# Projections of 256 columns as seven half-size products, and sums of magnitudes on ScalarE

## The chip, the cores and the metric

One Trainium2 chip, all 8 cores. Each core computes one sequence of the batch of 8 (2048 tokens of 1024 features) with the same program and its own copy of the weights; the cores exchange nothing. The metric is the device time in microseconds (us) of the slowest core.

## What is computed

One layer: a layer norm, two attention parts one after the other (global causal over a latent of 256, then local with a window of 256; 16 heads, 4 key heads), and a gated feed-forward part with weights rounded to -1, 0, 1 by their mean magnitude. All of it up to the feed-forward part is in f32.

```python
xn = layernorm(x)
s = xn + global_latent_attn(rmsnorm(xn), g_wq, g_kv_down, g_k_up, g_v_up, g_wo)
s = s + local_gqa_attn(rmsnorm(s), l_wq, l_wk, l_wv, l_wo)
# weights:     scale = 1 / clip(mean(|w|), 1e-5); clip(round(w * scale), -1, 1) / scale
# activations: scale = 127 / clip(max(|x|), 1e-5); round(x * scale) / scale
g = silu(bitlinear(silu(bitlinear(xn, w_gate)) * bitlinear(xn, w_up), w_down))
out = x + s * g
```

## The kernel before

The 2048 tokens go in four tiles t of 512. The first part of the program runs eight stages n = 0 to 7: n = 2t is tile t in the global layer ("layer 0"), n = 2t + 1 the same tile in the local one ("layer 1"). After them comes the feed-forward part for all tiles (rounded values in f16, weights in fp8).

A stage has input projections, attention and output projections. Features lie on the partitions, tokens on the columns. A projection step makes 256 features for 512 tokens: 2 halves of 128 features times 8 blocks of the inner dimension, so 16 f32 matmuls with 512 columns (L572, outputs L655). The trace shows each f32 matmul as two passes, so a step is 32 passes. Layer 0 has five such input steps (the latent and four of queries, Q0 to Q3), a short step for keys out of the latent (L579) and V out of it (L593, 256 columns). Layer 1 has five (keys, Q0 to Q3) and V with 256 columns out of the normed tile. Every stage has four output steps ("wo"), added to the tile by VectorE (L792, or L807 into P). In all 4 x (5 + 4 + 5 + 4) = 72 full steps, the 1280 + 1024 passes of L572 and L655.

Each key or query step feeds a "chain" (CHAINS, L185, sets the order): ScalarE copies and squares it (L866, L872), VectorE rotates it ("rope", L732 to L745), TensorE sums squares within heads ("ss", L605), ScalarE takes the inverse root (L877, L881), VectorE multiplies (L751), and SyncE moves the result by eight small DMAs into K or QA (L527, L528). The chains share two buffers rot[0], rot[1]: the rope of chain c waits until chain c - 2 has been moved away (wait_moved, L469). The first scores of a pair of heads wait in the same way for the keys and their queries.

The weights of a stage come in ten slices of 1 MB through a ring of three (load_slice, L487): slice w may be loaded when the step that used slice w - 3 is done.

The order of the work is one list, EVENTS, written out by events() (L188). Every engine runs through the same list and issues what it has for each event, strictly in this order. PSUM has three slots of two banks that the steps, the score units and the denominators take in turn (the fourth column of an event), and two banks for sums of P times V, which "ss" shares.

The feed-forward weights are read twice from HBM in pieces of 128 x 1024 through two buffers wf, placed among the other work by weigh() and PIECES: 96 pieces for the sums of magnitudes (VectorE, L1130), then, from the middle of n = 4, 96 pieces that VectorE rounds to fp8 (L1138, L1140). The next load into a buffer is issued by SyncE when the piece in it is done (L983 on). PIECES puts three pieces behind each output step of n = 0, 2, 4, 6.

## Time and profile before

| | |
|---|---|
| time, median of 3 runs | 2662.92 us (2661.61 to 3104.35) |
| the profiled execution | 2664.3 us, of which the span of the slowest core is 2662.5 us |
| spans of the eight cores | 2656.7 to 2662.5 us |
| mean granted TensorE clock of the cores | 0.991 to 0.994 |
| TensorE matmul busy | 2591.2 us, 97% |
| VectorE busy | 1701.7 us, 64% |
| ScalarE busy | 869.7 us, 33% |
| GpSimd busy | 44.0 us, 2% |

The profile is one execution, seen on the slowest core. Engines are PE (TensorE matmuls), PEld (its weight loads, which run beside matmuls), DVE (VectorE), ACT (ScalarE), POOL (GpSimd), SP (SyncE, which only issues DMAs). A q behind the name (SPq) is the engine's instruction queue. L12 is line 12 of the kernel. A matmul's end is modelled, so a step is timed from its start to the next start, as the chain of waits does. The granted clock is 1.00 where TensorE runs at 2.4 GHz and 0.50 where it runs at 1.2 GHz.

### The profile page before, as it was taken

How to read it: one execution, taken by the hardware profiler on the slowest of the kernel's cores; microseconds unless marked ns; L12 is line 12 of the kernel's file. 1: busy time of each engine (PE TensorE's matmuls, PEld its weight loads, DVE VectorE, ACT ScalarE, POOL GpSimd, SP SyncE). 2: the span in 40 equal slices, each digit the busy share in tenths (PEclk: the TensorE clock that was granted, in tenths of full speed). 3: DMA queues.
4: the chain of work that ended last, by engine and by line, in shares of the span. 5: the costliest groups of instructions: out<-in, count | busy, mean ns of one | idle time of the engine just before them, and what ended most of it. 6: DMA issues, size and time to landing. Idle time of an engine off the chain costs nothing.

```text
span 2662.5 us, 32160 instructions; the slowest of 8 cores (2656.7 to 2662.5 us)
## 1 busy us (share of the span) xinstructions
PE 2591.2 (97%) x10176; PEld 1153.6 (43%) x10176; DVE 1701.7 (64%) x1984; ACT 869.7 (33%) x1031; POOL 44.0 (2%) x85
## 2 busy tenths in 40 slices
PE   6999999999999999999999999999999999999997
PEld 2445444334554433345544333354544444444443
DVE  4654664783475478746845888664646887767663
ACT  2431331461152155411611655313413231322300
POOL 0000000000000000000000000000000000000001
PEclk8999999999999999999999999999999999999999
DMA  5435635434444543356354322364242224435134
GB/s 189 127 97 174 181 96 177 122 88 144 158 141 129 161 121 78 94 149 181 115 159 145 100 83 86 93 190 128 66 149 78 95 74 144 134 111 166 56 104 133
DMA packets 96610, 333.91 MB, mean 125 GB/s; under 512 B 14400, under 2 KB 27328, under 8 KB 83648
## 3 DMA queue, kind: packets, MB, share of 16 engines
q1 hardware_dynamic: 83904, 289.46, 36.5%
q0 software_dynamic: 11536, 41.95, 4.6%
q8 instruction: 87, 1.43, 0.2%
q14 instruction: 75, 0.61, 0.1%
q10 hardware_dynamic: 1008, 0.47, 0.1%
HBM read 273.10 MB, written 37.75 MB: 117 GB/s over the span
## 4 chain that ended last, share of the span: by engine, by line
PE 87%; DVE 5%; DVEq 3%; issue 2%; DMA 1%; ACT 1%; SPq 0%; ACTq 0%; POOL 0%; POOLq 0%
PE ps L572 19%; PE ps L655 15%; PE ps L1055 15%; PE ps L618 12%; PE ps L638 11%; PE ps L1077 7%; PE ps L593 3%; PE ps L646 2%; PE ps L605 1%; DVEq L1201 1%; DVE acc_t L773 1%; DMA wf<-wgu 1%; PE ps L579 1%; DVEq L1139 0%; PE ps L1042 0%
## 5 line engine op out<-in xcount | busy, mean ns | idle before, releaser
L572 PE MATMUL ps<-X,wring 128*128 128x512 f32 x1280 | 559.8, 596 | 11.0 <-ACT X L849 8.8
L889 ACT ACTIVATE P<-ps,consts 128x1024 f32<-128x1024 f32 (+1 forms) x448 | 399.1, 944 | 174.9 <-PE ps L618 144.2
L1055 PE MATMUL ps<-z,gu 128*128 128x512 f16 x2048 | 446.0, 380 | 4.2 <-DVE prod L1196 4.1
L655 PE MATMUL ps<-QA,wring 128*128 128x512 f32 x1024 | 447.1, 598 | 0.0
L618 PE MATMUL ps<-QA,K 64*128 64x512 f32 (+3 forms) x1984 | 374.0, 498 | 11.7 <-ACT P L889 11.7
L572 PEld LDWEIGHTS ps<-X,wring 128*128 128x128 f32 x1280 | 243.6, 191 | 319.8 <-issue 319.8
L638 PE MATMUL ps<-P,V 128*64 128x512 f32 (+3 forms) x1984 | 359.6, 488 | 4.5 <-DVE QA L784 2.7
L773 DVE TENSOR_TENSOR acc_t<-acc_t,P 128x1024 f32<-128x1024 f32 (+2 forms) x320 | 303.0, 947 | 12.5 <-DVE acc_t L773 0.9
L1055 PEld LDWEIGHTS ps<-z,gu 128*128 128x128 fp8e4 x2048 | 200.5, 98 | 248.7 <-issue 10.6
L655 PEld LDWEIGHTS ps<-QA,wring 128*128 128x128 f32 x1024 | 195.6, 192 | 251.5 <-issue 251.5
L618 PEld LDWEIGHTS ps<-QA,K 64*128 64x128 f32 x1984 | 168.7, 186 | 227.7 <-issue 217.6
L638 PEld LDWEIGHTS ps<-P,V 128*64 128x64 f32 x1984 | 123.0, 136 | 216.5 <-issue 196.2
L732 DVE TENSOR_TENSOR rot<-qr,cs_t 128x1024 f32<-128x1024 f32 x40 | 49.0, 1225 | 227.5 <-ACT qr L866 187.7
L866 ACT ACTIVATE qr<-ps 128x1024 f32<-128x1024 f32 x40 | 40.9, 1023 | 467.4 <-PE ps L572 450.3
L1077 PE MATMUL ps<-z,dnw 128*128 128x512 f16 x768 | 167.2, 379 | 0.0
L760 DVE TENSOR_TENSOR P<-P,tb_masks 128x256 f32<-128x256 f32 (+1 forms) x256 | 134.2, 535 | 24.2 <-ACT P L889 23.6
L1130 DVE TENSOR_REDUCE wabs<-wf 128x1 f32<-128x1024 f32 x96 | 114.6, 1212 | 30.1 <-DMA wf<-wgu 12.9
L1188 DVE TENSOR_TENSOR gt<-ps,tg 128x1024 f32<-128x1024 f32 x64 | 78.3, 1224 | 79.1 <-PE ps L1055 73.8
L1140 DVE SCALAR_TENSOR_TENSOR wq<-wf,mw,wneg 128x1024 fp8e4<-128x1024 f32 x96 | 123.3, 1285 | 7.2
L1237 ACT ACTIVATE ab<-prod 128x1024 f32<-128x1024 f32 x64 | 67.6, 1057 | 181.1 <-DVE prod L1196 142.7
L1077 PEld LDWEIGHTS ps<-z,dnw 128*128 128x128 fp8e4 x768 | 75.1, 98 | 90.9 <-issue 1.7
L1241 ACT ACTIVATE gt<-gt 128x1024 f32<-128x1024 f32 x64 | 67.7, 1057 | 125.5 <-DVE gt L1188 125.5
(128 smaller groups left out, 1771.2 us busy)
## 6 DMA issues: line engine op xcount, KB each, us to landing
wring<-wsl SPq DMA_DIRECT2D x80, 1024.0 KB, 8.1
wf<-wgu SPq DMA_DIRECT2D x128, 512.0 KB, 5.1
wf<-wdn SPq DMA_DIRECT2D x64, 512.0 KB, 4.5
gu<-qgu SPq DMA_DIRECT2D x64, 512.0 KB, 3.3
QA<-rot SPq DMA_DIRECT2D x256, 64.0 KB, 2.0
dnw<-qdn SPq DMA_DIRECT2D x16, 1024.0 KB, 5.2
X<-xL SPq DMA_DIRECT2D x16, 512.0 KB, 11.9
xn_scr<-X POOLq DMA_DIRECT2D x16, 512.0 KB, 4.4
```

What stands on the lines that cost most here:

```text
L572: mm = e.matmul(bank(k, u, b), ws[:, kc * 256 + b * 128:kc * 256 + b * 128 + 128], wx[:, kc * TW:(kc + 1) * TW], start=kc == 0, stop=kc == ...
L593: mm = e.matmul(out, lhs, rhs, start=kc == 0 and a % 2 == 0, stop=kc == nk - 1, skip_group_check=True)
L618: mm = e.matmul(bank(k, u, h)[:, q0:q0 + N], kt, q, start=True, stop=True)
L638: mm = e.matmul(acc_bank(k, i.p % 2)[64 * h:64 * h + 64, q0:q0 + N], v, p_of(k, i)[:, h * TW + q0:h * TW + q0 + N], start=i.opens and x == ...
L655: mm = e.matmul(bank(k, u, b), ws[:, kc * 256 + b * 128:kc * 256 + b * 128 + 128], k.QA[:, kc * TW:(kc + 1) * TW], start=kc == 0, stop=kc ...
L760: e.tensor_tensor(v, v, masks(k, i), ALU.mult).then_inc(m["mk"], 1)
L773: op = e.tensor_tensor(out, out, blocks(p_of(k, second))[:, :, bs, :], ALU.add)
L889: e.activation(queries(p_of(k, i), i), queries(slot(k, u), i), AF.Exp, bias=c_[:, 0:1], scale=0.125).then_inc(m["free%d" % (u % 3)], 1)
L1055: mm = e.matmul(bank(k, u, b), k.gu[:, o:o + 128], z[:, kc * TW:(kc + 1) * TW], start=kc == 0, stop=kc == NC - 1)
L1077: return e.matmul(out, k.dnw[:, o:o + 128], z2_of(k, n)[:, kc * TW:(kc + 1) * TW], start=kc == 0, stop=kc == 31)
L1130: e.reduce_sum(k.wabs[:, i:i + 1], wf, AX.X, apply_absolute_value=True).then_inc(m["wpd"], 1)
L1140: e.scalar_tensor_tensor(k.wq8[:, (i % 2) * 1024:(i % 2) * 1024 + 1024], wf, k.mw[:, 3 + mat:4 + mat], k.wneg[:, :], ALU.is_gt, ALU.subtra ...
```

## The change

It has two parts. **Seven products.** Each of the 72 full steps becomes a group of seven products P1 to P7. The inner dimension (1024) is cut into two halves of 512, the features into 2 x 128 and the tokens into 2 x 256, and a seven-product scheme replaces the eight half-size products. A product is four matmuls 128 x 128 with 256 columns (eight passes). It needs sums of weight blocks (s1 to s4, four operations of 128 x 512 per group, on GpSimd, in the buffer of the attention sums acc), sums of token blocks (t1 to t4, eight operations of 128 x 512 on VectorE, once for the inputs and once for the outputs of a stage), three copies of partial sums out of PSUM on ScalarE (snaps) and four additions of 256 columns on VectorE (more for outputs). Two groups run interleaved: P1 to P7 of a group stand in every second place, those of the next group between them. Small steps (V, K0, statistics, row scales) leave the three PSUM slots and take the two banks of the P-times-V sums ("aux").

In layer 0 the key chain moves from the second place to the third (K_LATE); V_SLICE says where the slice for keys and V stands in the ring. The hooks say behind which product of which group a chain's parts come. **Sums on ScalarE.** The 96 pieces of magnitudes are an Abs with an accumulated output on ScalarE; the three means become one. The rounding stays on VectorE. The places of all pieces are new.

The core of the diff (lines of plain renaming left out):

```diff
-CHAINS = (("Q0", "K", "Q1", "Q2", "Q3"), ("K", "Q0", "Q1", "Q2", "Q3"))
+CHAINS = (("Q0", "Q1", "K", "Q2", "Q3"), ("K", "Q0", "Q1", "Q2", "Q3"))
+K_LATE = 2
+LAST_CHAIN = ((2, 2, 3, 4), (1, 2, 3, 4))
...
+PRODUCTS = ("P1", "P5", "P6", "P2", "P7", "P3", "P4")
+GROUPS = [(("lat", "Q0", "Q1", "Q2", "Q3"), ("K", "Q0", "Q1", "Q2", "Q3"))[n % 2] + ("wo0", "wo1", "wo2", "wo3")
+          for n in range(2 * NT)]
+GROUP_SLICE = ((0, 1, 2, 4, 5, 6, 7, 8, 9), (0, 1, 2, 3, 4, 6, 7, 8, 9))
+V_SLICE = (3, 5)
...
+def order_of_groups(gs):
+    at = [(7 * q + 2 * c, g, c) for q, g in enumerate(gs) for c in range(7)]
+    at = [(3 if (g, c) == (gs[1], P1) else 7 if (g, c) == (gs[1], P5) else s, g, c) for s, g, c in at]
+    return sorted(at)
...
+    moved = {(a, P1): 2, (a, P5): 4, (b, P1): 6, (b, P5): 7, (a, P6): 8, (a, P2): 9, (b, P6): 10, (a, P7): 11,
+             (a, P3): 12, (c, P1): 13, (a, P4): 14, (b, P2): 15, (b, P7): 16}
...
+            yield "pp", n, (g, c), None
...
+            if g + 1 < 18 * NT and j != 4 and c in (P5, P6, P7, P3):
+                yield "sw", n, (g + 1, {P5: 0, P6: 1, P7: 2, P3: 3}[c]), None
+            if c == P4:
+                yield "ldw", n, 10 * n + GROUP_SLICE[n % 2][j] + 3, None
...
+    def chain(hooks, n, g, c, at):
+        hooks.setdefault((g, P4), []).append(("pf", n, c))
+        for r, key in enumerate(at):
+            hooks.setdefault(key, []).append(("rope", n, (c, r)))
...
+        for j in range(5):
+            if j > 1 or not layer:
+                add((g + j, P3), ("weigh", gap))
+            if j and gap:
+                add((g + j, P6), ("weigh", 1))
...
+            add((g + 1, P2), ("latf", n, 0))
+            chain(hooks, n, g + 1, 0, ((g + 2, P2), (g + 3, P1), (g + 2, P7)))
+            add((g + 3, P6), ("ss", n, 0))
+            chain(hooks, n, g + 2, 1, ((g + 3, P2), (g + 4, P1), (g + 3, P7)))
+            add((g + 2, P4), ("K0", n, 0))
+            add((g + 3, P7), ("pf", n, 2))
+            add((g + 4, P5), ("rope", n, (2, 0)))
+            add((g + 3, P3), ("rope", n, (2, 1)), ("rope", n, (2, 2)))
+            add((g + 4, P6), ("ss", n, 1))
+            chain(hooks, n, g + 3, 3, ((g + 4, P2), (g + 4, P7), (g + 4, P7)))
+            hooks[(g + 4, P7)] = [("rope", n, (3, 1)), ("ss", n, 2), ("V", n, 0), ("rope", n, (3, 2))]
+            chain(hooks, n, g + 4, 4, ((g + 4, P4),) * 3)
...
+            add((g, P7), ("st", n, 0))
+            chain(hooks, n, g, 0, ((g + 1, P2), (g + 1, P7), (g + 2, P5)))
+            add((g + 2, P6), ("ss", n, 0))
+            chain(hooks, n, g + 1, 1, ((g + 2, P2), (g + 3, P1), (g + 2, P7)))
+            add((g + 3, P6), ("ss", n, 1))
+            chain(hooks, n, g + 2, 2, ((g + 3, P2), (g + 4, P1), (g + 3, P7)))
+            add((g + 4, P6), ("ss", n, 2))
+            chain(hooks, n, g + 3, 3, ((g + 4, P2), (g + 4, P7), (g + 4, P7)))
+            hooks[(g + 4, P7)] = [("rope", n, (3, 1)), ("V", n, 0), ("rope", n, (3, 2)), ("weigh", 2 * gap)]
...
+            add((g + j, P4), ("wo", n, j))
+            add((g + j, P6), ("weigh", (out + 1) // 2))
+            add((g + j, P3), ("weigh", out // 2))
...
+            add((g + 1, P3), ("lnst", t + 1, 0), ("lnx", t + 1, 0), ("lnv", t + 1, 0), ("lnw", t + 1, 0))
+            add((g + 2, P6), ("lnx", t + 1, 1))
...
+            add((g + 2, P2), ("qt", 0, 0))
+            add((g + 3, P6), ("qb", 0, 0))
+            add((g + 3, P7), *[("qz", 0, a) for a in range(4)])
+            add((g + 3, P3), *[("lgu", 0, a) for a in range(4)])
...
+    if what == "ldw" and 3 <= i < 20 * NT:
+        load_slice(e, k, i)
...
-            wait_moved(e, k, 5 * n + 1 + i.p // 2)
+            wait_moved(e, k, 5 * n + LAST_CHAIN[layer][i.p // 2])
...
+    if c == 0:
+        e.wait_ge(m["wl%d" % (w % 3)], 16 * (w // 3 + 1))
+        if g in LAST_USES:
+            for u in LAST_USES[g]:
+                wait_free(e, k, u)
+        if g > 2:
+            e.wait_ge(m["cx"], g - 2)
...
+    elif p == "P6":
+        e.wait_ge(m["sw"], WEIGHT_SUM[(g, 1)])
+        e.wait_ge(m["sa"], g + 1)
+        if first:
+            e.wait_ge(m["tx"], phase + 6)
+        lhs, rhs = sum_blocks(k, n, out, 1, 1)
+    elif p == "P2":
+        if g:
+            e.wait_ge(m["cc"], READ[(g - 1, P3)])
...
+    elif p == "P3":
+        e.wait_ge(m["sw"], WEIGHT_SUM[(g, 3)])
+        e.wait_ge(m["cc"], READ[(g, P2)])
...
+        mm = e.matmul(dst, lhs[a], rhs[a], start=a == 0 and p in ("P1", "P5", "P2", "P3"), stop=a == 3,
+                      skip_group_check=True)
+    mm.then_inc(m["pr"], 1)
...
+def vector_rope(e, k, n, i, part):
+    m, c, cs = k.sem, 5 * n + i, k.cs
+    o = k.rot[c % 2]
+    sqs = k.sqs[:, (c % 2) * TW:(c % 2 + 1) * TW]
+    own = n % 2 == 0 and i == K_LATE
+    src = raw(k, n, i)
+    q = ring_unit(k, units_until(n) + 4) if own else src
+    e.drain()
+    if part == 0:
+        wait_copied(e, k, n, i)
+        if c >= 2:
+            wait_moved(e, k, c - 2)
+        e.wait_ge(m["cs"], 16 * (n + 1))
+        if own:
+            e.wait_ge(m["sq"], c + 1)
...
+        e.tensor_tensor(quarter(o, 0, 0), half_y(k, g), snaps(k, n, out, 0), ALU.add).then_inc(m["cc"], 1)
...
+        e.activation(snaps(k, n, out, i), half_x(k, g), AF.Copy).then_inc(m[("sa", "sb", "sc")[i]], 1)
...
+        e.tensor_tensor(s1, A21, A22, ALU.add).then_inc(m["sw"], 1)
+    if c == 1:
+        e.drain()
+        e.tensor_tensor(s2, s1, A11, ALU.subtract).then_inc(m["sw"], 1)
+    if c == 2:
+        e.tensor_tensor(s3, A11, A21, ALU.subtract).then_inc(m["sw"], 1)
+    if c == 3:
+        e.drain()
+        e.tensor_tensor(s4, A12, s2, ALU.subtract).then_inc(m["sw"], 1)
...
-            e.reduce_sum(k.wabs[:, i:i + 1], wf, AX.X, apply_absolute_value=True).then_inc(m["wpd"], 1)
...
+        e.activation(wf, wf, AF.Abs, accum_out=k.wabs[:, i:i + 1]).then_inc(m["wpd"], 1)
...

```

## Rows read from the trace of the kernel before

**Rows 1.** The page: busy time, and the chain that ended last, by engine.

```profile
PE 2591.2 (97%) x10176; PEld 1153.6 (43%) x10176; DVE 1701.7 (64%) x1984; ACT 869.7 (33%) x1031; POOL 44.0 (2%) x85
...
PE 87%; DVE 5%; DVEq 3%; issue 2%; DMA 1%; ACT 1%; SPq 0%; ACTq 0%; POOL 0%; POOLq 0%
```

**Rows 2.** The chain of waits: start us, us, what, xcount.

```profile
413.97 27.46 PE ps L572 x64
441.44 3.43 PE ps L579 x8
444.87 3.45 PE ps L593 x16
...
1211.52 13.81 PE ps L593 x64
1225.33 0.86 PE ps L605 x2
```

**Rows 3.** Groups by shape: busy us, mean ns of one | idle before, releasers.

```profile
L1140 DVE SCALAR_TENSOR_TENSOR wq<-wf,mw,wneg 128x1024 fp8e4<-128x1024 f32 x96 | 123.3, 1285 | 7.2
...
L1130 DVE TENSOR_REDUCE wabs<-wf 128x1 f32<-128x1024 f32 x96 | 114.6, 1212 | 30.1 <-DMA wf<-wgu 12.9 <-DMA wf<-wdn 12.1 <-ACT rot L909 5.1
...
L1138 DVE TENSOR_SCALAR wneg<-wf,mw 128x1024 bf16<-128x1024 f32 x96 | 71.8, 748 | 38.0 <-DMA wf<-wgu 18.9 <-DMA wf<-wdn 12.8 <-ACT rot L909 5.4
...
L751 DVE TENSOR_TENSOR rot<-rot,rn_t 128x1024 f32<-128x1024 f32 x40 | 49.0, 1225 | 5.1 <-ACT rn_t L881 1.1 <-issue 0.4
...
L593 PEld LDWEIGHTS ps<-wring,X 128*128 128x128 f32 x256 | 48.6, 190 | 8.3 <-issue 1.9
...
L738 DVE TENSOR_TENSOR sqs_t<-sq_t 128x512 f32<-128x512 f32 x36 | 24.6, 684 | 0.0
...
L877 ACT ACTIVATE lq<-ps 128x512 f32<-128x512 f32 x40 | 23.9, 597 | 54.2 <-PE ps L605 51.3
...
L773 DVE TENSOR_TENSOR acc_t<-acc_t,P 128x256 f32<-128x256 f32 x48 | 20.3, 422 | 3.5 <-DVE acc_t L773 0.9
...
L1237 ACT ACTIVATE ab<-xnf 128x1024 f32<-128x1024 f32 x16 | 16.9, 1056 | 17.9 <-DVE am_t L1157 16.9
```

**Rows 4.** Stage window, n=4 outputs: us, PE, PEld, DVE, ACT, POOL, clock, DMA, GB/s.

```profile
1124.00:1187.00 63.00, 60.97 (x140) 26.34 (x138) 25.94 (x25) 8.95 (x14) 0.00 (x0) 0.99 0.58 149
```

**Rows 5.** The page's DMA issues: count, KB each, median us to landing.

```profile
wring<-wsl SPq DMA_DIRECT2D x80, 1024.0 KB, 8.1
...
QA<-rot SPq DMA_DIRECT2D x256, 64.0 KB, 2.0
```

**Rows 6.** DMA issues of 60 to 70 us: a slice load alone.

```profile
wring<-wsl SPq DMA_DIRECT2D x1, 1024.0 KB, 5.2
```

**Rows 7.** The chain of waits where eight issues move one head chain.

```profile
1248.69 1.23 DVE rot L751
...
1249.98 0.52 SPq L527
...
1254.26 2.58 DMA QA<-rot
```

**Rows 8.** VectorE's timeline, outputs of n=4: start us, us, operation [idle, releaser].

```profile
1151.24 0.75 DVE L1138 TENSOR_SCALAR wneg<-wf,mw 128x1024 bf16<-128x1024 f32 x1 [4.43 <-DMA wf<-wgu]
```

**Rows 9.** Timeline of PE ahead of the outputs of n=6.

```profile
1699.67 1.98 PE L646 MATMUL ps<-acc_t,tb_ones 128*64 128x512 f32 x4 [3.12 <-DVE acc_t L773]
```

**Rows 10.** Window of PE after that wait: us, busy, clock, DMA, GB/s.

```profile
1700.00:1705.00 5.00, 5.00 (x8) 0.50 0.96 312
```

**Rows 11.** VectorE's timeline: the layer-norm statistics of a next tile.

```profile
387.34 0.69 DVE L689 TENSOR_TENSOR sqs_t<-ps,lq 128x512 f32<-128x512 f32 x1 [0.61 <-ACT lq L830]
...
394.47 0.43 DVE L697 TENSOR_SCALAR cb<-sqs_t 128x512 f32<-128x512 f32 x1
```

**Rows 12.** VectorE's timeline: the rounding that the feed-forward part waits for.

```profile
1949.96 1.23 DVE L1178 TENSOR_TENSOR xnf<-xnf,sx 128x1024 f32<-128x1024 f32 x1
...
1956.98 0.69 DVE L1180 TENSOR_SCALAR z<-xnf 128x1024 f16<-128x1024 f32 x1
```

More of the change, by code:

```diff
@@ L237, in events @@
             yield "lxf", 0, 0, None
+        yield "ldw", n, 10 * n + V_SLICE[layer] + 3, None
+        SLOTS.begin((0, 1, 2))
+        for a in range(3):
+            GROUPS_AHEAD[len(SLOTS.of) + a] = 9 * n + 5
         u = UNITS[n]
@@ new lines, in events @@
+                yield "den", n, x, use()
+        yield "sw", n, (9 * n + 5, 2), None
+        yield "sw", n, (9 * n + 5, 3), None
+        LAST_USES[9 * n + 5] = tuple(SLOTS.last)
+        hooks = {}
+        outputs(hooks, n)
+        gs = list(range(9 * n + 5, 9 * n + 9))
+        if n == 2 * NT - 1:
+            yield from run(order_of_groups(gs), hooks)
+            break
+        inputs(hooks, n + 1)
+        gs += list(range(9 * n + 9, 9 * n + 14))
+        yield from run(order_across(gs, *gs[4:7]), hooks)
@@ L296, in events @@
+    SLOTS.begin((0, 1, 2))
+    for a in range(3):
+        GROUPS_AHEAD[len(SLOTS.of) + a] = 18 * NT
     for t in range(NT):
@@ new lines, in aux_uses, with wait_aux, aux_after @@
+def aux_uses():
+    tab, sums = {}, 0
+    for what, n, i, _ in EVENTS:
+        if what == "ss":
+            sums += 1
+            tab[("ss", n, i)] = sum(1 for key in tab if key[0] != "ss")
+        if what in AUX_NAMES:
+            tab[(what, n)] = (sum(1 for key in tab if key[0] != "ss"), sums)
+    return tab
+AUX = aux_uses()
+def wait_aux(e, k, what, n):
+    e.wait_ge(k.sem["axf"], AUX[(what, n)][0] + 1)
+def aux_after(what, n):
+    if what == "lnst":
+        return 2 * n
+    return n if what in ("st", "K0", "V") else NT if what == "wmean" else 2 * NT
@@ new lines, in wait_aux_free, with counts_of, product @@
+def wait_aux_free(e, k, what, n):
+    c, sums = AUX[(what, n)]
+    if c:
+        e.wait_ge(k.sem["axd"], c)
+    if sums:
+        e.wait_ge(k.sem["lss"], sums)
+def counts_of(what):
+    keys = [i for kind, _, i, _ in EVENTS if kind == what]
+    return {key: c + 1 for c, key in enumerate(keys)}
+PRODUCT = counts_of("pp")
+READ = {key: c + 1 for c, key in enumerate(key for key in PRODUCT if key[1] in (P6, P2, P7, P3))}
+WEIGHT_SUM = counts_of("sw")
+def product(g, c):
+    return PRODUCT[(g, c)]
@@ new lines, in half_y, with half_w, quarter, ring_unit @@
+def half_y(k, g):
+    return k.ps[:, 5 * 512:5 * 512 + 256]
+def half_w(k, g):
+    return k.ps[:, 5 * 512 + 256:6 * 512]
+def quarter(ap, b, h):
+    return ap[:, b * 512 + h * 256:b * 512 + h * 256 + 256]
+def ring_unit(k, i):
+    return k.P[:, (i % RING) * 1024:(i % RING) * 1024 + 1024]
+def units_until(n):
+    return sum(len(UNITS[a]) for a in range(n))
+def t_sum(k, n, out, c):
+    if out:
+        return ring_unit(k, units_until(n + 1) + c)
+    return ring_unit(k, units_until(n) + (5, 0, 1, 2)[c])
@@ L476, in wait_free, with wait_groups @@
 def wait_free(e, k, u):
-    e.wait_ge(k.sem["free%d" % (u % 3)], u // 3 + 1)
+    e.wait_ge(k.sem["free%d" % slot_of(u)], SLOTS.nth[u] + 1)
+def wait_groups(e, k, u):
+    G, a = GROUPS_AHEAD[u], slot_of(u)
+    x = max(g for g in range(G) if g % 3 == a)
+    e.wait_ge(k.sem["cx"], x + 1)
+    if a == 2:
+        e.wait_ge(k.sem["cc"], READ[(G - 1, P3)])
+    else:
+        z = max(g for g in range(G) if g % 2 == a)
+        e.wait_ge(k.sem["cc"], READ[(z, P7)])
 def wslice(k, w):
@@ L662, in vector_attention, with sum_blocks @@
+def sum_blocks(k, n, out, a, b):
+    return ([w_sum(k, a)[:, c * 128:c * 128 + 128] for c in range(4)],
+            [t_sum(k, n, out, b)[:, c * 256:c * 256 + 256] for c in range(4)])
 def vector_attention(e, k, ev):
```

710 lines of the change are left out of this document (459 added, 251 removed), and 1 row of the table SEMS.

## The prediction

> **What bounds the kernel now.** I read the page's busy times first, then the chain of waits, then groups by shape, then timelines of the stages that the change rewrites. TensorE is busy 97% of the span and holds 87% of the chain that ended last; VectorE has 64%, ScalarE 33%, and GpSimd issues DMAs and little else [rows 1]. So a pass saved on TensorE is saved in time, as long as nobody makes TensorE wait. The second thing to see is how much room each step leaves to the others: two steps of 32 passes last 27.46 us, 13.73 us each [rows 2], and with three PSUM slots a late VectorE had more than a step of grace. In the output projections of n = 4 VectorE works 25.9 of 63 us and ScalarE 9.0 [rows 4].
>
> **What the change removes.** A pass with 512 columns costs 27.46/64 = 0.429 us, one with 256 columns and new weights each time 13.81/64 = 0.216 us [rows 2]. Weights do not bind that: a load takes 190 ns and lies under the pass before [rows 3]. A step was 32 x 0.429 = 13.73 us; a group is 56 x 0.216 = 12.09 us (a product 1.73 us). 72 groups save 72 x 1.64 = 118.5 us. This is the whole gain. The 96 sums of magnitudes leave VectorE (1.21 us each [rows 3]) for ScalarE (Abs 1.06 us; the accumulation has no row, I bound it between nothing and the 1.21 us it replaces). Neither engine sets the end there, so I cost this move at nothing. Its cover is that a copy of a partial sum is wanted three products (5.2 us) after its product; ScalarE waiting up to 4.4 us for a piece, as VectorE does now [rows 8], still fits, and without the cover the excess would fall on every group with three pieces (eight of them in n = 0 and 2).
>
> **What it adds, hidden.** Four additions of 256 columns per group, 0.42 us each (price of an addition from SBUF [rows 3]), eight token sums of 512 columns per half stage at 0.68 us: some 3 us per group on a VectorE with half its time free. The addition for P3 of one group is due two products (3.5 us) later, before P2 of the next; that slack replaces the step of grace. The weight sums on GpSimd have no row at all. From below they take nothing; from above they would bound the group at 12.09/4 = 3.0 us each. The nearest row is VectorE's 0.68 us for 512 columns. Each is due about six products (10 us) after its buffer is free, so in the sum I cost them at nothing and keep the rest for the range.
>
> **What it adds, on the path.** I wrote the places of the products of a stage side by side and looked, for each wait of TensorE, at what is between.
>
> *The ring of slices in layer 0.* The slice for keys and V stands fourth and is held from early on to the end of the inputs. So the slice of Q2 goes into the place of Q0's, is loaded when P4 of Q0 is done, and P1 of Q2 comes only one product later. A load takes 5.2 us alone [rows 6] and 8.1 in the median [rows 5]; here a half-size piece of the feed-forward weights is often beside it, so 6.2 less 1.73, a stall of 4.5 us (3.5 to 6.4). For Q3 the same with K0 (3.43 [rows 2]) and a product between: 1.5 us (0 to 3). Four stages: 18 + 6 = 24 us. Layer 1 has V's slice last and stays clear. V in layer 0 also waits for ScalarE to read the "ss" before it out of the same bank, 0.60 [rows 3] and hops, 0.75 us, 3 in all.
>
> *The key chain in layer 0.* The first scores now wait for chain 2. Its "ss" stands near the end, and its VectorE multiplication stands behind the rope of chain 3, which waits until chain 1 is moved, whose "ss" is only three products older. Counted from the end of Q3's P6: "ss" 0.86 [rows 2], two ScalarE operations of 0.6, the multiplication 1.23 [rows 3], with a piece ahead on ScalarE 4.3 us; eight issues and the landing, 1249.93 to 1256.84, 6.9 us [rows 7]; rope part 0 (1.23 + 0.68), an addition (0.42), part 1 (1.9) and the multiplication (1.23), with hops 5.8; another move of 6.9. That is 23.9 us. TensorE meanwhile has two "ss" (1.7), five products (8.7), V 3.45 [rows 2] and the 0.75, 14.6 us. Stall 9.3 us in n = 0 and 2 (8.5 without the piece). In n = 4 and 6 two rounding pieces (0.75 + 1.28 each [rows 3]) stand on VectorE in front of the first multiplication instead: 13 us. Sum 45 us. Before, this chain had a whole step behind it.
>
> *The clock.* After a wait of 3.12 us [rows 9] TensorE was granted 0.50 (1.2 GHz) for the next 5 us, 2.5 us lost [rows 10]. I take 1.5 us for each of the eight long waits above (0 to 2.5): 12 us.
>
> *Output heads.* P1 now waits until ScalarE has read the last denominator, 0.60 and hops, 0.8 us, eight times: 6.
>
> *The start.* P6 of the first group needs token sums that stand behind the last normed block and its scaling: 3 us.
>
> *Rounding pieces in the outputs of n = 4 and 6.* The three pieces of a group now stand within three products. VectorE's turn is 3 x 2.03, a wait for the third piece's load (4.43 in the row [rows 8]; 3.8 here, since one piece lies between), four additions 1.7, output sums 1.5, a sum of squares 1.23 and hops of 0.5: 14.8 us against 12.09. About 9 us per stage, 18.
>
> *Statistics of the next tile (n = 1, 3, 5).* VectorE's block of 7.6 us [rows 11] waits for 3.4 us of TensorE and is followed by another 2.5; P3 of the next output group needs an addition behind it: 15.5 us against 13.8 that TensorE has. 1.7, 1.7 and, with a piece, 3.7: 7 us.
>
> *The feed-forward start.* The four roundings last 7.7 us [rows 12]; a whole output step covered them, now two products (3.5 us) with the copy before: 5 us once.
>
> The stalls come to 24 + 3 + 45 + 12 + 6 + 3 + 18 + 7 + 5 = 123 us. 2664.3 - 118.5 + 123 = 2668.8 us for the profiled execution, whose time is 1.4 us above the median: 2667 us. The gain is real and given back, most of it in the inputs of layer 0, 84 us in four stages.
>
> **Rivals.** *The gain survives.* If the waits in the inputs of layer 0 are shorter than I count (the small moves overlap, the slice is there), the sum loses up to 84 us: 2583. For it: TensorE's queue has nothing else that must be slower. Against it: both follow from the order in the list, and the shortest rows still give 3.5 and 8.5 us, four times. With these shortest values, heads, start and feed-forward start alone, it is 2664.3 - 118.5 + 14 + 34 + 6 + 3 + 5 = 2608, less 1.4, 2606.
>
> *GpSimd holds VectorE up.* If a weight sum keeps VectorE's operations on two SBUF inputs waiting, at 0.68 us each a group gets 2.7 us of VectorE time more. It decides where VectorE already has no room: the outputs of n = 4 and 6, of n = 5, and the inputs of n = 5 and 6, 22 groups, 60 us: 2727. From there each late addition beyond two products (3.5 us) is a stall of TensorE. Against it: in the other 50 groups VectorE has 3 to 4 us free. The Trainium skill, "SBUF — State Buffer", section "Who interferes with whom", states that a VectorE instruction with two SBUF inputs and a GpSimd instruction that reads SBUF share a read port by an exclusive lock, so that the later one waits for the earlier to end. By that rule this rival holds, and the time would be 2727 rather than 2667; the trace of before has no GpSimd arithmetic that could bear it out.
>
> *ScalarE becomes late.* In n = 0 and 2 its pieces wait for loads; if the third blocks copies by 1 us more than the 5.2 us, eight groups lose 8 us. That stays inside the forecast.
>
> **How the numbers follow.** Two per cent (2610 to 2716) is about what a measurement of this kernel can tell from no change. The forecast case, gain and stalls cancel, has 0.58. The gain survives (below 2610): 0.20, though even the shortest rows hardly get there, as a wait that I misplaced would be worth 24 or 45 us. GpSimd or other late additions (above 2716): 0.22, since stalls I did not see can only add. The range runs from the shortest rows, 2606, to that rival, 2727.
>
> **What would show it.** Right, if the groups' passes of 256 columns stay at 0.216 us; if TensorE waits four times some 4 us for wring at a P1 and four times 9 to 13 us for K's move ahead of the first scores of layer 0, with the clock at 0.50 behind; if the inputs of layer 0 get longer than before and those of layer 1 about 8 us shorter; if VectorE waits for wf in the outputs of n = 4 and 6. The lock would show as VectorE operations of two SBUF inputs well above 0.68 us per 512 columns near GpSimd's sums. Wrong, if 256-column f32 passes of the products run slower than V's did, or if the first scores of layer 0 start at once.

## The result and the profile after

The changed kernel takes 2878.22 us in the median against 2663.52 us before: a ratio of 1.0798, 95% interval 1.0754 to 1.0843. It is slower by 8%, 211 us above the forecast and outside its range. (In some executions a whole die is granted about 0.81 of the clock for long stretches, in the kernel before too; where that touched an experiment I compare stretches without it, or the shortest span of a core in its runs with 2855.4 us for the changed kernel, from its profiled execution, and 2653 to 2658 us for the one before.) Another execution of the changed kernel had a shortest span of 2842.4 us, so a difference of two shortest spans is known to some 13 us.

The page of the kernel after, its slowest core: busy times, granted clock over the span, shares of the chain that ended last, and the slice loads. They answer to [rows 1] and [rows 5].

```profile
PE 2586.1 (90%) x11900; PEld 1533.6 (53%) x11900; DVE 1930.4 (67%) x2360; ACT 1024.5 (36%) x1439; POOL 456.5 (16%) x373
...
PEclk8899998788999989999999899998999999999999
...
PE 66%; DVE 11%; DVEq 9%; DMA 5%; issue 4%; ACT 2%; SPq 2%; POOL 0%; POOLq 0%; ACTq 0%
...
wring<-wsl SPq DMA_DIRECT2D x80, 1024.0 KB, 6.6
```

TensorE is busy 5 us less than before, though 118.5 us of passes are gone, and its share of the chain fell from 87% to 66%. What came into the chain is VectorE with its queue, 20% after 8%. For an account I take core 7, the core of [rows 1], whose span grew from 2662.5 to 2863.1 us, +200.6. Its busy line after:

```profile
PE 2569.0 (90%) x11900; PEld 1530.2 (53%) x11900; DVE 1930.2 (67%) x2360; ACT 1022.5 (36%) x1439; POOL 456.6 (16%) x373
```

TensorE idles 294.1 us after and 71.3 before: +222.8. Its busy time fell by 22.2 instead of 118.5, so the passes that are left took 96.3 us more, at a lower granted clock. 222.8 + 96.3 - 118.5 = 200.6. Nothing of it lies in the end: the outputs of n = 7 take 57.18 us (57.19 before) and the feed-forward part 687.56 (687.53). All of it lies before the outputs of n = 7, which begin at 2107.9 us instead of 1904.9. That start is the mark that I follow through the experiments.

Windows of core 7 of the kernel after: from:to, us, then busy time and count of PE, PEld, DVE, ACT, POOL, and granted clock, DMA share, GB/s. The first is the outputs of n = 1 with the inputs of n = 2, the second the outputs of n = 2 with the inputs of n = 3.

```profile
386.95:563.45 176.50, 137.22 (x542) 110.72 (x543) 88.59 (x111) 51.78 (x96) 51.70 (x43) 0.90 0.40 131
679.80:817.25 137.45, 132.51 (x585) 113.06 (x585) 73.52 (x96) 51.64 (x99) 47.66 (x34) 0.97 0.49 157
```

The same two stretches of the kernel before, core 7:

```profile
355.34:492.03 136.69, 136.69 (x328) 61.85 (x327) 67.32 (x67) 26.75 (x35) 4.25 (x8) 1.00 0.52 157
606.11:749.74 143.63, 143.63 (x370) 69.78 (x368) 59.49 (x59) 23.29 (x31) 0.00 (x0) 0.99 0.49 157
```

Nine groups should save 14.8 us of each. The second stretch keeps 6.2 of it; the first, where layer 0 has its inputs, loses 39.8 and falls to a clock of 0.90. What TensorE waits for on that core (waiting line, releaser: total us, times, longest):

```profile
PE ps L1005 <- DMA wring<-wsl: 57.1, 12, 8.1
PE ps L1005 <- DVE qr L1241: 51.0, 13, 9.5
PE ps L915 <- DMA K<-rot: 22.8, 4, 6.3
PE ps L1005 <- DVE P L1217: 14.8, 10, 3.4
PE ps L1005 <- ACT lat L1387: 14.5, 3, 5.9
PE ps L902 <- DVE P L1167: 14.0, 4, 4.5
```

The ring and the key chain, which I had forecast, are 80 us of it; the lines with DVE are additions that come late (L1167 is a multiplication of the rope), and I had forecast few of those. Why they come late, the groups by shape show (busy us, mean ns of one | idle before). The first line is an addition that took 684 ns before, like its neighbour in [rows 3].

```profile
L1171 DVE TENSOR_TENSOR sqs_t<-sqs_t,cb 128x512 f32<-128x512 f32 x36 | 34.2, 951 | 0.0
...
L1208 DVE TENSOR_TENSOR P<-X 128x512 f32<-128x512 f32 x16 | 20.3, 1308 | 0.0
...
L1440 POOL TENSOR_TENSOR acc_t<-wring,acc_t 128x512 f32<-128x512 f32 x72 | 105.8, 1469 | 70.1 <-PE ps L1005 64.3 <-issue 5.8
...
L1437 POOL TENSOR_TENSOR acc_t<-wring 128x512 f32<-128x512 f32 x72 | 101.0, 1403 | 168.0 <-PE ps L1005 124.4 <-PE ps L943 43.4
```

A weight sum on GpSimd takes 1.4 to 1.5 us, not VectorE's 0.68, and VectorE's additions of two SBUF operands are 1.4 to 1.9 times as long in these rows. One such meeting, in the timeline of core 7 (start us, us, engine, operation):

```profile
407.61 1.56 POOL L1435 TENSOR_TENSOR acc_t<-acc_t,wring 128x512 f32<-128x512 f32 x1 [0.46 <-PE ps L1005]
...
408.11 2.14 DVE L1029 TENSOR_TENSOR rot<-X 128x1024 f32<-128x1024 f32 x1
...
410.18 1.21 DVE L1041 TENSOR_TENSOR rot<-rot,sq_t 128x1024 f32<-128x1024 f32 x1
```

The addition of 1024 columns, for the next tile's layer norm, begins inside the sum, which ends at 409.17, and itself ends 1.08 us after that, close to the 1.21 us of the next one, which runs alone.

### The profile page after: what moved, and what is told of

The parts are those of the page before. It is cut to its first block, busy times and chain, and to the rows that moved or that the text cites. A ratio compares the mean times of both kernels' runs of the same rounds, so it can differ in the third digit from the quotient of the medians.

```text
span 2882.2 us, 39341 instructions; the slowest of 8 cores (2855.4 to 2882.2 us)
## 1 busy us (share of the span) xinstructions
PE 2586.1 (90%) x11900; PEld 1533.6 (53%) x11900; DVE 1930.4 (67%) x2360; ACT 1024.5 (36%) x1439; POOL 456.5 (16%) x373
## 4 chain that ended last, share of the span: by engine, by line
PE 66%; DVE 11%; DVEq 9%; DMA 5%; issue 4%; ACT 2%; SPq 2%; POOL 0%; POOLq 0%; ACTq 0%
PE ps L1005 18%; PE ps L1569 13%; PE ps L915 12%; PE ps L935 11%; PE ps L1591 6%; DVEq L1233 2%; PE ps L889 2%; DMA wring<-wsl 2%; PE ps L943 2%; DVE wq L1652 1%; DMA s_scr<-P 1%; DVEq L1651 1%; SPq L829 1%; DVEq L1713 1%; SPq L830 1%
## 5 line engine op out<-in xcount | busy, mean ns | idle before, releaser
L1005 PE MATMUL ps<-P,acc_t 128*128 128x256 f32 x1728 | 430.7, 401 | 52.4 <-DVE P L1217 18.6
L915 PE MATMUL ps<-QA,K 64*128 64x512 f32 (+3 forms) x1984 | 393.7, 520 | 35.7 <-DMA K<-rot 27.2
L1005 PEld LDWEIGHTS ps<-P,acc_t 128*128 128x128 f32 x1728 | 348.7, 203 | 116.9 <-issue 63.6
L1569 PEld LDWEIGHTS ps<-z,gu 128*128 128x128 fp8e4 x2048 | 200.6, 98 | 253.8 <-issue 16.5
L1432 POOL TENSOR_TENSOR acc_t<-wring 128x512 f32<-128x512 f32 x72 | 99.0, 1376 | 1317.3 <-PE ps L943 982.5
L1005 PE MATMUL ps<-X,wring 128*128 128x256 f32 x640 | 169.8, 415 | 67.0 <-DMA wring<-wsl 54.4
L1005 PEld LDWEIGHTS ps<-X,wring 128*128 128x128 f32 x640 | 133.0, 210 | 95.9 <-issue 75.5
L1387 ACT ACTIVATE rec_t<-ps 128x256 f32<-128x256 f32 x120 | 46.0, 384 | 362.5 <-PE ps L1005 321.9
L1652 DVE SCALAR_TENSOR_TENSOR wq<-wf,mw,wneg 128x1024 fp8e4<-128x1024 f32 x96 | 135.1, 1408 | 7.5 <-issue 0.4
L1005 PE MATMUL ps<-P,wring 128*128 128x256 f32 x576 | 139.9, 387 | 0.0
L1005 PE MATMUL ps<-QA,wring 128*128 128x256 f32 x512 | 124.5, 392 | 10.1 <-ACT lq L1356 7.5
L1753 ACT ACTIVATE ab<-prod 128x1024 f32<-128x1024 f32 x64 | 67.6, 1057 | 181.0 <-DVE prod L1708 142.6
L1437 POOL TENSOR_TENSOR acc_t<-wring 128x512 f32<-128x512 f32 x72 | 103.9, 1443 | 172.1 <-PE ps L1005 128.1
```

The lines of the kernel that those rows point to most:

```text
L915: mm = e.matmul(bank(k, u, h)[:, q0:q0 + N], kt, q, start=True, stop=True)
L1005: mm = e.matmul(dst, lhs[a], rhs[a], start=a == 0 and p in ("P1", "P5", "P2", "P3"), stop=a == 3, skip_group_check=True)
L1432: e.tensor_tensor(s1, A21, A22, ALU.add).then_inc(m["sw"], 1)
L1437: e.tensor_tensor(s3, A11, A21, ALU.subtract).then_inc(m["sw"], 1)
L1569: mm = e.matmul(bank(k, u, b), k.gu[:, o:o + 128], z[:, kc * TW:(kc + 1) * TW], start=kc == 0, stop=kc == NC - 1)
L1652: e.scalar_tensor_tensor(k.wq8[:, (i % 2) * 1024:(i % 2) * 1024 + 1024], wf, k.mw[:, 3 + mat:4 + mat], k.wneg[:, :], ALU.is_gt, ALU.subtra ...
```

## The experiments

My theory after the comparison: three causes and their sequel. GpSimd's sums lengthen VectorE's operations; the rounding pieces of the feed-forward weights no longer find room on VectorE; the ring and the key chain stall layer 0; and behind each stall the clock falls. The rivals: the sums are merely late for their products; the ring is only a matter of a queue; the move of the magnitudes to ScalarE costs something.

**GpSimd's sums taken away.** The products take plain blocks in the place of s1 to s4.

```diff
-        lhs, rhs = sum_blocks(k, n, out, 0, 0)
+        lhs, rhs = [A[:, 0, a, 1, :] for a in range(4)], sum_blocks(k, n, out, 0, 0)[1]
...
-        gpsimd_weight_sum(e, k, *i)
```

> The changed kernel without GpSimd's sums of weight blocks: the products take plain blocks of the slice instead, so the projections are not the reference's. Theory of the lock: VectorE's operations on two SBUF inputs return to 0.68 us for 512 columns and 1.23 for 1024, its busy time falls from 1930 to some 1800 us, and the time falls by 60 to 150 us to 2730 to 2820. Theory of the queues: VectorE's operations shorten the same way, but slices, copies of ScalarE and the key's move are as late as before, so the time falls by 10 to 30 us only, to 2850 to 2870.

The shortest span is 2771.6 us, 84 less than the 2855.4 and 71 less than the 2842.4 (the median, 2852, stands beside 2831 of the kernel before on that chip). Page, a group and the window of n = 2 and 3 of this kernel:

```profile
PE 2626.2 (92%) x11900; PEld 1567.1 (55%) x11900; DVE 1804.0 (63%) x2360; ACT 1025.4 (36%) x1439; POOL 43.8 (2%) x85
...
L1167 DVE TENSOR_TENSOR sqs_t<-sqs_t,cb 128x512 f32<-128x512 f32 x36 | 24.7, 685 | 0.0
...
675.52:804.08 128.56, 127.32 (x584) 110.14 (x584) 59.81 (x95) 51.71 (x99) 0.00 (x0) 1.00 0.51 168
```

VectorE's busy time falls by 126 us with the same 2360 instructions, its additions are back at 0.685 us, and the stretch of n = 2 and 3 reaches 128.56 us on core 3 (130.2 to 131.5 on five others): 143.63 - 15.07, the whole gain of nine groups. Late sums or long VectorE operations? The next kernel lets GpSimd add and leaves the sums unread.

```diff
-        e.wait_ge(m["sw"], WEIGHT_SUM[(g, 0)])
...
     else:
+        e.wait_ge(m["sw"], WEIGHT_SUM[(g, 3)])
         e.wait_ge(m["sc"], g + 1)
```

> The kernel without sums of weights in its products, but with GpSimd still making them: no product reads them, and TensorE looks only once per group, at P4, that they are done. If the lock is their cost, VectorE's operations are as long as in the changed kernel (busy some 1930 us, 512 columns at 0.95 to 1.1 us near a sum) and the output projections of n = 7 begin at 2085 to 2120, as there. If it was TensorE's waiting for late sums, VectorE's lengthening is harmless and they begin near the 2040 of the kernel without sums.

It takes 2880.1 us (before on that chip 2665.1), as long as the changed kernel, and VectorE is as long busy as there:

```profile
PE 2586.8 (90%) x11900; PEld 1533.2 (53%) x11900; DVE 1933.2 (67%) x2360; ACT 1023.1 (36%) x1439; POOL 454.0 (16%) x373
```

So it is for the most part not that products wait for their sums (TensorE waits for POOL 5.3 us in all on core 7 of the changed kernel). The outputs of n = 7 begin at 2081 to 2103 us on six cores of this kernel, where cores 6 and 7 of the changed kernel have 2100 and 2108, so some 10 us may be that. The rest is VectorE: ScalarE's busy time is the same in all three kernels, 1023 to 1025 us. The sums hurt through VectorE.

**The sums of magnitudes alone.** The kernel before, with the Abs on ScalarE and nothing else.

```diff
-            e.reduce_sum(k.wabs[:, i:i + 1], wf, AX.X, apply_absolute_value=True).then_inc(m["wpd"], 1)
+        e.activation(wf, wf, AF.Abs, accum_out=k.wabs[:, i:i + 1]).then_inc(m["wpd"], 1)
```

> The kernel before with one part of the change alone: the sums of magnitudes of the feed-forward weights are accumulated by ScalarE. Both theories put the loss into the interleaved products, so 2655 to 2670. If ScalarE's Abs (1.05 and 0.19 us) holds up its copies and exponentials, 2670 to 2700.

Shortest span 2657.3 against 2655.6 us: it costs nothing, and gives nothing, as VectorE did not bind. ScalarE's timeline of the changed kernel shows the price, an Abs and a second instruction that reads the accumulator:

```profile
434.35 1.04 ACT L1744 ACTIVATE wf<-wf 128x1024 f32<-128x1024 f32 x1
...
435.30 0.19 ACT L1744 ACTIVATION_READ_ACCUMULATOR wf<-wf 128x1 f32 x1
```

**The pieces moved out of the way.** All 192 pieces in one block in the outputs of n = 7, so that nothing before that mark has a piece in it.

```diff
-PIECES = ((1, 4, 3), (1, 0, 2), (1, 16, 3), (1, 0, 2), (1, 18, 3), (1, 0, 1), (1, 27, 3), (1, 0, 0))
+PIECES = ((0, 0, 0),) * 8
...
+            add((g + 1, P3), ("weigh", 96), ("weigh", 200))
```

> The changed kernel with all 96 sums of magnitudes and all 96 roundings of the feed-forward weights moved out of the eight stages, into one block in the last stage's output projections; the block lengthens the end by some hundreds of us, so the time is read up to the start of the output projections of n = 7, 2108 us in the changed kernel and 1905 in the one before. If the pieces make VectorE and ScalarE late for the products and keep slice loads waiting on SP's queue, this falls by 60 to 90 us, to 2020 to 2050, and the idle time of TensorE in the outputs of n = 4 and 6 from 20 us to under 8. If GpSimd's lock alone makes them late, by less than 30 us.

The mark comes at 1986 us, 122 earlier, well beyond what I expected. At the start of the outputs of n = 3, where no piece has been rounded, it is 858.4 against 877.6, 19 us; so some 103 us belong to the rest, where VectorE rounds. The outputs of n = 4 with the inputs of n = 5 fall from 162.47 us to

```profile
1198.38:1332.02 133.64, 129.83 (x584) 111.09 (x584) 75.83 (x96) 30.27 (x57) 47.36 (x34) 0.99 0.25 79
```

VectorE's 115.5 us in that stretch of the changed kernel became 75.8. TensorE waited there for VectorE 19.9 us (L1241 13.5, L1217 3.4, L1171 3.0) and for slices only 1.6, so it is the work on the pieces and not their loads. Is it their crowding (three pieces behind one product) or their sum? The changed kernel with one piece at a time in n = 4 and 6, and more of them under the attention:

```diff
-PIECES = (..., (1, 18, 3), (1, 0, 1), (1, 27, 3), (1, 0, 0))
+PIECES = (..., (1, 26, 1), (1, 0, 1), (1, 36, 1), (1, 0, 1))
```

> The changed kernel with the roundings spread otherwise: one instead of three pieces per group in the output projections of n = 4 and 6, the 16 others in the attention of n = 4 and 6. If it is the clump of three roundings and the wait for the third one's load that makes VectorE late, the stages behind (162 and 159 us in the changed kernel) fall to 140 to 148, and the attention of n = 4 and 6 grows by under 5 us each: 25 to 35 us less in all. If any rounding beside the products costs its time, they fall in proportion, by 12 of 25 pieces, to 148 to 152.

The mark comes at 2071 us, 37 less. The two stretches gain 19.9 (142.6) and 21.3 us (138.0), the two attentions give back 3.3 and 2.9. So a third of the price of the pieces comes back by placing them otherwise. Number and crowding changed together here; that the two stretches fell below the 148 to 152 us of a price in proportion to the number speaks for the crowding.

**Both, then the ring, then the keys.** Each kernel keeps the edits of the one before it: sums and pieces away; then the slices of Q2 and Q3 loaded in 64 of 2048 columns; then the keys of layer 0 moved to a place that nobody reads, with constants as keys.

```diff
+    if w >= 3 and w % 20 in (4, 5):
+        e.dma_start(out=wslice(k, w)[:, 0:64], in_=k.wsl[w % 20][:, 0:64]).then_inc(k.sem["wl%d" % (w % 3)], 16)
...
+        if name == "K" and layer == 0:
+            kb, a, wd = k.kd, 0, TW
...
-LAST_CHAIN = ((2, 2, 3, 4), (1, 2, 3, 4))
+LAST_CHAIN = ((1, 1, 3, 4), (1, 2, 3, 4))
```

> The same without GpSimd's sums of weight blocks too (plain blocks stand in for them, so the projections are not the reference's). If lock and pieces are separate costs they add up: 84 us of the sums and what the run above shows, 1950 to 1980 at the start of the output projections of n = 7. If both act through the same thing, a VectorE without room, the two together give little more than the larger one, 1990 to 2025.

> The same, and the slices of Q2 and Q3 in layer 0 are loaded in 64 of 2048 columns only (the rest of the place keeps older weights), so that their P1 hardly waits. If the ring is a cost of its own, its four pairs of waits of some 4 to 7 us and the half clock behind them go: 30 to 60 us less than the run above. If the stage is bound by the key's chain, as in the run with the loads on ScalarE's queue, the first scores wait that much longer and it is within 15 us of the run above.

> The same, and the move of layer 0's new keys goes to a place that no scores read (K0 holds a constant), so the first scores no longer wait for it. If the key's chain is what bounds the inputs of layer 0, each first wait of 6 to 13 us goes, with the half clock behind: 40 to 70 us less than the run above, and the start of the output projections of n = 7 comes at 1830 to 1880, below the 1905 of the kernel before: the gain of the products is then seen. If something else is left, it stays above 1905.

The window of the outputs of n = 1 with the inputs of n = 2, first without sums and pieces:

```profile
379.13:540.25 161.12, 130.78 (x543) 107.62 (x543) 75.44 (x111) 34.24 (x62) 4.23 (x8) 0.92 0.27 92
```

then with the short loads:

```profile
367.94:515.16 147.22, 126.98 (x542) 104.51 (x543) 75.43 (x111) 34.31 (x62) 4.23 (x8) 0.96 0.26 87
```

then with the keys elsewhere:

```profile
349.49:490.14 140.65, 128.58 (x543) 105.93 (x543) 72.83 (x108) 32.83 (x60) 4.24 (x8) 0.95 0.25 87
```

Each window is of one core; two cores of one run differ by some 4 us. 176.50, 161.12, 147.22, 140.65: of the 39.8 us that this stretch lost, sums and pieces are 15.4, the ring 13.9, the keys 6.6. It still stands 18.7 us above the 121.9 (136.69 - 14.8) that nine groups would give. What TensorE waits for in that last window:

```profile
PE ps L1007 <- ACT lat L1389: 4.2, 1, 4.2
PE ps L1007 <- DMA wring<-wsl: 3.9, 2, 3.7
PE ps L906 <- DVE P L1169: 1.7, 1, 1.7
PE ps L1007 <- DVE QA L1138: 1.3, 1, 1.3
```

On core 2, whose window this is, the mark comes at 1899.2 us, below the 1904.9 of the kernel before, although two later stretches ran at a granted clock of 0.86: with the four causes away the gain of the products begins to show. Without sums and pieces alone it came at 1933 and 1944 us on two cores, earlier than the 1950 that I had expected at best, so these two nearly add up.

**Ring and keys alone,** out of the changed kernel:

> The changed kernel, sums and pieces kept, with the two waits of layer 0's inputs taken away alone: the slices of Q2 and Q3 are loaded in 64 of 2048 columns, and the new keys are moved to a place that no scores read (K0 holds a constant). If these are costs of their own, each stage with inputs of layer 0 loses the 15 to 20 us that they took from the kernels without sums and pieces, and the output projections of n = 7 begin 60 to 80 us earlier, at 2030 to 2050 where the changed kernel has 2108. If VectorE and ScalarE are late there anyway, less than 35 us.

Shortest span 2800.9 us, 54 less (41 less than the 2842.4; median 2823.2 beside 2665.1 of the kernel before); the mark comes at 2057, 51 earlier where I expected 60 to 80. The costs don't add up in any order: one wait hides behind the next.

**The ring as a queue.** In the changed kernel SyncE issues the slice of Q3 behind eight moves. Timeline of core 7, PE and SyncE's queue:

```profile
91.21 1.89 PE L1005 MATMUL ps<-P,wring 128*128 128x256 f32 x8
...
94.93 0.59 SPq L829 DMA_DIRECT2D QA<-rot  x1
...
99.27 0.57 SPq L830 DMA_DIRECT2D QA<-rot  x1
99.95 0.51 SPq L793 DMA_DIRECT2D wring<-wsl  x1
```

The product that held the place ends at 93.1 us, the load is issued 6.9 us later, behind eight moves of which the first and the last are shown. So I let ScalarE issue the slices.

```diff
 def scalar_attention(e, k, ev):
...
+    if what == "ldw" and 3 <= i < 20 * NT:
+        load_slice(e, k, i)
```

> The changed kernel, with the loads of the weight slices issued from ScalarE's queue in place of SP's, where they stand behind refills that wait for a sum of magnitudes and behind eight moves of a key or query. Theory of the queues (TensorE waits mostly for things that stand behind others in an in-order queue, and each such wait is paid again as a clock of 0.50): the waits of TensorE for wring, 54 us before, fall under 25 us (Q2's stays, as its place comes free only one product ahead), and the time falls by 40 to 60 us to 2820 to 2840. Theory of the lock (GpSimd's sums lengthen VectorE's operations, and VectorE is late for TensorE): the waits for wring shrink but others take their place, 2865 to 2885.

The waits of TensorE in this kernel:

```profile
PE ps L913 <- DMA K<-rot: 48.7, 4, 13.5
...
PE ps L1003 <- DMA wring<-wsl: 27.2, 7, 6.1
```

On core 2 the ring's wait is half of the 57.1 on core 7 of the changed kernel, and the keys' twice the 22.8. The shortest span is 2857.2 us, no gain, and the theory of the queues missed: other waits took their place, as the other theory had it, but the key's and not VectorE's. As I read it, the key chain ran while TensorE waited for the slice, and without that wait TensorE meets the keys earlier.

**The clock.** After a wait TensorE ran its next products at half speed; the granted clock from 78.62 to 84.50 us, behind the stall below, is 0.50 (1.2 GHz). Timeline of core 7 of the changed kernel, the first slice stall:

```profile
78.62 3.75 PE L1005 MATMUL ps<-X,wring 128*128 128x256 f32 x8 [8.10 <-DMA wring<-wsl]
82.16 4.90 PE L1005 MATMUL ps<-P,acc_t 128*128 128x256 f32 x16
```

To price that, passes that nobody reads fill the waits ahead of P1 of Q2 and Q3 and of the first scores in layer 0, twelve places.

```diff
+        if layer == 0 and g % 9 in (3, 4):
+            for _ in range(WARM):
+                e.matmul(half_x(k, g), tb["ones"][:, :], tb["masks"][:, 0:256], start=True, stop=True)
```

> The changed kernel with 28 extra passes of 256 columns (6.05 us) on constants ahead of three waits of each layer 0 stage: P1 of Q2, P1 of Q3, and the first scores; their results are overwritten. If the clock of 0.50 follows from an idle TensorE, the waits for wring and for K's move are filled, the products behind them take 1.73 us in place of 3.75, and the 16 passes of scores 3.46 in place of 4.6 to 6.7; that gives back 5 to 9 us per stage, 2840 to 2860 in all. If the clock is lowered by something else, these stay at half speed and the time is 2875 to 2900.

> The changed kernel with half as many extra passes on constants ahead of P1 of Q2, P1 of Q3 and the first scores of layer 0: 28 passes of 256 columns, 6.05 us at full clock, where the run before had 56, 12.1 us (a matmul in f32 is two passes). The waits in these places were 5 to 8 us. If the clock of 0.50 follows from the wait, the products behind these places take 1.7 to 1.9 us for eight passes where they took 3.4 to 3.75, and the stages with the inputs of layer 0 are 5 to 9 us shorter than in the changed kernel although TensorE does more, 20 to 36 us in all. If it does not follow from the wait, they are as long or longer.

The first of the two used 28 matmuls, 56 passes, and so 12.1 us instead of the 6.05 that I had expected: 145 us of passes for about 80 us of waits, and still only 31 us longer (2886.3). With half as many (75 us) the shortest span is 2831.5, 24 us less than the changed kernel (11 less than the 2842.4); the mark comes at 2076 to 2083 us on four cores, where it came at 2100 and 2108 on two of the changed kernel. Its timeline at the same stall:

```profile
67.91 6.21 PE L972 MATMUL ps<-tb_masks,tb_ones 128*128 128x256 f32 x28
...
73.95 1.89 PE L1014 MATMUL ps<-X,wring 128*128 128x256 f32 x8
...
75.68 3.62 PE L1014 MATMUL ps<-P,acc_t 128*128 128x256 f32 x16
```

The same products take 1.89 and 3.62 us instead of 3.75 and 4.90. So these twelve places alone cost some 24 us by the mark through the clock, and 11 by the closest pair of spans.

**A version for less.** Seven products only where no key chain is near (outputs of layer 0, inputs of layer 1), eight plain ones elsewhere; pieces in the plain stages (first) or mostly under the attention (second).

```diff
+def seven(g):
+    return (g // 9) % 2 == (0 if g % 9 >= 5 else 1)
...
-            yield from run(order_of_groups(list(range(5))), hooks)
+            yield from run(order_plain(list(range(5))), hooks)
```

> Seven products only where the runs so far show room for them: the output projections of layer 0 and the inputs of layer 1. The other 36 groups are eight plain products of 256 columns (64 passes, 13.8 us), one group after the other, with no sums of weights or tokens; most roundings stand in the attention of n = 4 and 6 and in the output projections of layer 1. If the form of the products itself loses (lock, half clock, short turnaround wherever it stands), the four stages with seven products stay at the 138 to 162 us of the changed kernel and the total stays above the 2663 of the kernel before. If the loss lies in what else VectorE, ScalarE and the queues have to do in a stage, these four take 134 to 138 us against 142 to 146 before, the others 137 to 143 against 137 to 139, and the total comes to 2625 to 2660.

> The kernel of e13 with its pieces placed by what its trace showed: no sum of magnitudes in the attention of n = 0, 1 and 3 (where ScalarE's exponentials then came late and the stage took 57.9 and 52.1 us for 52.3 and 49.6), one rounding in place of three per group in the output projections of n = 5 (151.9 us for 136.7), 22 and 30 in place of 27 and 36 in the attention of n = 4 and 6 (181.6 and 243.8 us for 175.4 and 235.6). If pieces cost only where VectorE or ScalarE has no room, these five stages come back to within 3 us of the kernel before, the four stages with seven products stay at 133 to 139 us, and the total is 20 to 30 us under e13's, at 2635 to 2660, 0 to 1% under the kernel before. If a piece costs its time wherever it stands, the total stays at e13's.

Windows of the first: n = 1 and 2 plain, n = 2 and 3 seven products, n = 5 and 6 plain with pieces.

```profile
356.26:495.71 139.45, 137.62 (x615) 116.46 (x615) 60.10 (x92) 45.31 (x75) 4.29 (x8) 1.00 0.56 183
610.44:744.10 133.66, 130.29 (x585) 111.55 (x585) 74.14 (x95) 34.53 (x65) 45.76 (x34) 0.98 0.28 95
...
1323.43:1475.35 151.92, 141.28 (x615) 118.14 (x615) 98.17 (x133) 23.07 (x33) 4.53 (x8) 0.98 0.58 181
```

The four stretches with seven products gain 8.9, 10.0, 8.6 and 5.7 us, but the pieces that no longer fit beside them cost 15.2 in the last. With the pieces under the attention that stretch takes 140.55 us, and the attentions of n = 4 and 6 take 186.0 and 246.2 instead of 175.2 and 235.5, where I expected at most 3 more. The shortest spans are 2676.2 and 2676.1 us against 2653.4 and 2653.3; the second's ratio is 0.989, interval 0.9775 to 1.0004, which settles nothing. Both totals miss what I expected (2660 at most), and neither kernel is shown to beat the one before.

## Why the prediction was wrong, point by point

The account by the mark (start of the outputs of n = 7). The gain of 68 groups, 111.8 us, would put it at 1904.9 - 111.8 = 1793; it came at 2108, so stalls and clock took 315 us where I had 123 for the whole kernel, 5 of them behind the mark. The last two marks of the table are estimates: one core had 1944.0 and 1899.2, and I replaced what it ran at a lower granted clock by the same stretches of other cores or kernels (1925 and 1861). Without ring and keys no core ran n = 3 and 4 or n = 5 and 6 above 0.87, so these get the 140.65 us of n = 1 and 2.

| taken away, one after the other | mark | worth | predicted |
|---|---|---|---|
| nothing | 2108 | | |
| the pieces | 1986 | 122 | 18 |
| GpSimd's sums too | 1925 | 61 (71 to 84 taken first) | 0 |
| ring and keys too | 1861 | 64, with their clock | 24 + 45 + 12 |
| left | 1793 | 68 | 19: V 3, heads 6, start 3, statistics 7 |

**What held.** A pass of 256 columns stayed at 0.216 us (on core 7 a product of eight passes starts at 405.51 us, the next at 407.24), so the 118.5 us were there: 128.56 us in the stretch without stalls. The first scores of layer 0 waited for K's move, P1 of Q2 and Q3 for wring, the clock at half behind them, and the four stages of layer 0 were worth some 64 us of the 81 (24 + 45 + 12) that I had put there, 51 when taken alone. The Abs on ScalarE was free in the kernel before, as the sum had it. The feed-forward start waited 5.5 us (predicted 5), V 4.5 (3), the output heads 7.6 (6).

**Where the sum failed first: "in the sum I cost them at nothing".** GpSimd's sums cost 71 to 84 us when taken away alone. Two things in that step were wrong. The price "The nearest row is VectorE's 0.68 us for 512 columns" was half of the real 1.40 to 1.47. The Trainium skill, "Trainium Architecture — The Big Picture", section "The five engines, in one table", puts streaming elementwise work on GpSimd at half VectorE's speed; the rows agree. And I asked only whether the sums are in time for TensorE, while they act on VectorE. The rival "GpSimd holds VectorE up" named the place and had 0.22, but it was priced at 0.68 us per sum, on the 22 groups without room, 60 us, and its 2727 us were still 151 short. Its reason against, "in the other 50 groups VectorE has 3 to 4 us free", failed: the outputs of n = 2 and the inputs of n = 3, without any rounding, still lose 4 us to the sums in the mean of the cores (134.8 to 130.6), 8.9 between the two windows shown (137.45 to 128.56). The average room of a group, as I read it, doesn't help an addition that is due two products later. The Trainium skill, "SBUF — State Buffer", section "Who interferes with whom", states that such a pair of operations shares a port by an exclusive lock; the 408.11 row and the kernel with unread sums agree with it.

**"About 9 us per stage, 18": the rounding pieces.** All pieces together were worth 122 us, some 103 of them where VectorE rounds. I had counted VectorE's turn in the outputs of n = 4 and 6 only, with operations at their undisturbed durations, and left out that pieces stand in every stretch from the inputs of n = 4 on (the first rounding is at 998.6 us) between additions that TensorE now waits for. Before the change a piece stood under a step with a step of grace; that grace, as I read it, is what the seven products use up. Part of the 122 is the sums' doing: with those gone first, the pieces are worth about 100 to 110 (2108 - 84 - 1925 = 99, with 71 it is 112).

**"The clock ... 12 us".** The right mechanism, mis-sized: 96 us on core 7. I had counted eight long waits at 1.5 us. TensorE had 12 waits for slices, 13 for L1241, 10 for L1217 and more; one stall of 8.10 us shows 1.86 + 1.28 us lost in the two rows behind it, and the twelve filled places gave 11 to 24 us. The term grew because the other terms did.

**The ring.** Q2's waits were 8.1, 4.7, 3.5 and 7.5 us, 24 in all where the sum had 18. Q3's were 6.7 to 7.4, not 1.5, 28 for 6, since I timed the transfer and not its issue: eight moves stand ahead of it on SyncE, 6.9 us. (The terms that I named for Q3 give 6.2 - 3.43 - 1.73 = 1.0, not 1.5.) **The key chain** was 5.4 to 6.3 us, not 9.3 to 13, because it ran on under the ring's longer wait. Ring and keys are one wait in two places (80 us on core 7 for 24 + 45), as the run with ScalarE's issues shows.

**"Statistics ... 7".** The idle time of layer 1's outputs is larger, and on another path than the one I followed. In the outputs of n = 1, ScalarE scales the next tile ahead of a copy that TensorE waits for; timeline of core 7 of the changed kernel:

```profile
432.87 1.32 ACT L1305 ACTIVATE X<-X,tb_norm_w 128x512 f32<-128x512 f32 x2
...
434.09 0.36 ACT L1387 ACTIVATE lat<-ps 128x256 f32<-128x256 f32 x1
...
434.59 6.22 PE L1005 MATMUL ps<-P,acc_t 128*128 128x256 f32 x16 [4.45 <-ACT lat L1387]
```

I had looked at VectorE's block alone. This wait comes in three layer-1 outputs (14.5 us in all), and 4.2 us of it still stand in n = 1 without sums, pieces, ring and keys. Most of the 68 us that are left lies in these three stretches: 18.7 us above nine groups' gain measured in n = 1 and 2, and by the same 140.65 us 15.7 and 18.7 in the others. Beyond this wait, the last slice waits and 6.7 us of clock (128.58 busy against 121.9) in n = 1 and 2, I have not taken it apart. So "Statistics ... 7" was too small, and what fills the rest stays open. (Its named parts, 7.6, 3.4, 2.5 and an addition of 0.42, also give 13.9 us and not 15.5.)

**Left open.** The 19 us that the pieces cost up to the outputs of n = 3 may be ScalarE's time or the loads; no run separates them, so the Abs on ScalarE is not shown to be free beside the products.

## What to carry to other kernels

Price a transformation by the engine that it loads, at the points where another engine waits for it: here a gain in TensorE passes that shortened every deadline turned free work on VectorE (rounding, additions, work of other parts) into stalls, although VectorE's busy share is 67%. Arithmetic moved to GpSimd beside a VectorE that adds from SBUF was paid on VectorE, with 126 us of busy time. And when stalls overlap, take causes away one after the other in one chain of kernels: removed alone, a cause shows what the next wait leaves of it.
